# Putting softmax weights into edge order: GpSimd's scatter for 84 columns, or for 54 with TensorE one-hot products for the other 30

## The chip, the cores and the metric

The kernel runs on one core of a Trainium2 chip. The metric is device microseconds (us) of one execution; the figure quoted is the median of three runs. All times below are in us unless marked ns. Engines are named as the profile names them: PE is TensorE's matmul, PEld its weight load, DVE is VectorE, ACT is ScalarE, POOL is GpSimd, SP is SyncE.

## The reference

A graph layer with N = 50,000 nodes, E = 25,000 edges, D = 128 features and H = 4 heads. `dst` is sorted, `src` is not. In the reference the softmax runs over edges with the same `src`, and the messages are summed over edges with the same `dst`:

```python
key = (x[dst] @ Wk + bk).reshape(-1, H, DH)
msg = (x[src] @ Wm + bm).reshape(-1, H, DH)
query = (x[src] @ Wq + bq).reshape(-1, H, DH) / sqrt(DH)
scores = sum(query * key, axis=2)                       # one per edge and head
e = exp(scores - segment_max(scores, src)[src])
alpha = e / segment_sum(e, src)[src] * count(src)[src]  # the softmax weights
out = segment_sum(msg * alpha, dst)
h = relu(batchnorm(out @ W1 + b1)) @ W2 + b2
y = layernorm(x + h)
```

An edge whose `src` occurs once has alpha = 1, whatever its score. So the kernel computes scores only for edges that share their `src` with another.

## The kernel before, in words

**Layout.** The 25,000 edges are padded to 25,088 = 196 tiles (`TILES`) of 128. Seven tiles make a message group (`U = 7`, `GW = 896` elements wide), so there are 28 groups. Edge number e stands in tile e // 128, place e % 128.

**Stages.** (1) DVE sorts the edges by `src` (to about 200 us in the trace). Beside it POOL gathers rows of x by indirect DMA, seven per group (L499), for groups 0 to 18 (`EARLY = 19`), and `messages(g)` turns each group on PE (seven transposes, `flip`, L1435), copies it with ACT (L611), multiplies it by Wm on PE (`wide`, L1430 and L1431) and copies it to `big` with ACT (L614). (2) The edges that share a `src` fit in at most 42 tiles of pairs (`PT = 42`, two members of a pair, `a` = 0 and 1). POOL gathers rows for them in 18 blocks; PE, ACT and DVE make scores. (3) The softmax runs on DVE over a 42 x 128 layout, in segmented scans (`forward`, `backward`). Each scan needs a carry from partition to partition: DVE stops, PE makes three small transposes in two steps (`cross`, L1494, L1495, L1499), and DVE goes on. There are four such crossings after the scores, then eight transposes back (L1564), two copies (L1197) and the semaphore `weights_ready`. (4) The weights now lie in `weight[p, a, t, h]`, an array of 84 columns (a, t) of 128 edges with 4 heads each, in `src` order. They must be put in edge order. (5) The 784 numbers per partition are read back (SP, L391), split into three bf16 parts (`split_weights`, on DVE for the first quarter, on POOL for three quarters), turned, expanded over the features, multiplied into the messages, and summed by `dst` with DVE's scan (L1294). (6) Batch norm, W2, scatter of edge results (L597), and the dense pass with the layer norm.

**Step 4 before.** A table `alpha_d` in HBM is first filled with 1.0. POOL then issues 84 indirect DMAs (L559), one for each column of `weight`; `back_i` says where each edge's four numbers go, and pads are dropped by the bounds check. After the last one has landed, POOL releases SP (`a_all`), which reads the table back in four parts; DVE waits for the first.

**What sets the order.** Each engine's program is written out by hand and runs in its own order; semaphores tie them. PE has two halves of PSUM for a message group: `PS[0]` and `PS[1]` for even groups, `PS[2]` and `PS[3]` for odd ones. `cross` uses `PS[3]`, the scores' transposes `PS[0]`, the transposes back `PS[0]` and `PS[1]`. Message groups 19 to 23 (`EARLY` to `SHADE - 1`) are gathered by POOL behind the pairs, and turned on PE only after `weights_ready`. Each message group also lets ACT issue one 896 KB DMA that writes zeros to `z_d` (L612).

Of the kernel before, what the change touches and what calls it, by code (L numbers as in the profile page):

```python
# [17 lines left out]
H = 4  # L18
# [4 lines left out]
U = 7  # L23
# [20 lines left out]
BLANK = 7  # L44
WIDE = SORT + P
# [31 lines left out]
def build(nc, x, src, dst, Wk, bk, Wm, bm, Wq, bq, W1, b1, gamma, beta, W2, b2, y):  # L77
    ctx = ExitStack()
    with ctx:
# [93 lines left out]
        spots = t1[:, 0:4 * PT]  # L173
        xin = [room[:, i * CW:(i + 1) * CW] for i in range(4)]
# [6 lines left out]
        ended = zring[:, 0:2, :]  # L181
        pair = lambda t, a: t[:, a:a + 2, :].rearrange("p a n -> p (a n)")
# [10 lines left out]

        turned_weights = [PS[n][0:96, 0:GW] for n in (0, 1, 3, 1)]
# [28 lines left out]
        ones_made, ones_out = sem("ones_made"), sem("ones_out")  # L223
        a_out, a_all = sem("a_out"), sem("a_all")
# [71 lines left out]
        def turn_in_slot(g):  # L296
            return sum(slot_of(b) == slot_of(g) for b in range(g + 1))

# [145 lines left out]
        def _(pool):  # L444
# [111 lines left out]
            with pool.Else():  # L556
                for t in range(PT):
# [4 lines left out]
                pool.wait_ge(a_out, 16 * 2 * PT)  # L562
# [3 lines left out]
            for n in range(1, 4):  # L566
                pool.wait_ge(a_in[n], 16)
                split_weights(pool, step, whole, n)
                pool.sem_inc(rest_split, 1)
# [32 lines left out]
        def _(act):  # L602
# [3 lines left out]
            def messages(g):  # L606
                p = g % 2
# [3 lines left out]
                act.activation(ringA[:, p, :], PS[2 * p][:, 0:GW], ACT.Identity).then_inc(mx_kept, 1)  # L611
                act.dma_start(nodes(z_d, g), zring[:, 0:2, :].rearrange("p a n -> p (a n)")).then_inc(zeroed, 16)  # L612
                act.wait_ge(m_made, g + 1)
                act.activation(group(big, g), PS[2 * p + 1][:, 0:GW], ACT.Identity,  # L614
                               bias=bmc[:, 0:1]).then_inc(m_kept, 1)

# [14 lines left out]
            with act.If(many > 0):  # L631
# [4 lines left out]
                act.activation(both[:, 0:H * SORT], both[:, 0:H * SORT], ACT.Exp).then_inc(soft_exp, 1)  # L636
            with act.Else():
                for k in range(BLOCKS):
# [5 lines left out]
                    if is_query(k):  # L644
                        j = k // 3
                        if j >= 2:
# [3 lines left out]
                                       bias=bqc[:, 0:1]).then_inc(q_kept, 1)  # L650
                act.wait_ge(soft_act, 1)
                act.activation(both[0:PT, 0:2 * H * P], both[0:PT, 0:2 * H * P], ACT.Exp).then_inc(soft_exp, 1)

            for g in range(EARLY, SHADE):
                messages(g)
# [95 lines left out]
        def _(dve):  # L751
# [319 lines left out]
            step.settle()  # L1071
            step(dve.scalar_tensor_tensor(back_i[:, :, :], tmp_i, float(TILES), back_i[:, :, :], ALU.mult, ALU.add))
# [8 lines left out]
            def softmax(R, W, same, paired):  # L1081
# [107 lines left out]
                if paired:  # L1189
# [6 lines left out]
                    for a in range(2):  # L1196
                        step(dve.tensor_copy(weight[:, a, :, :].rearrange("p t h -> p h t"),  # L1197
                                             PS[a][:, 0:H * P].rearrange("p (h t) -> p h t", h=H)[:, :, 0:R]))
# [7 lines left out]
            with dve.If(many > 0):  # L1206
# [24 lines left out]
                dve.wait_ge(gen_done, SORT + 1)  # L1231
                for _ in softmax(P, SORT, same2, False):
                    pass
# [192 lines left out]
        def _(pe):  # L1426
# [31 lines left out]
            def messages(g):  # L1458
                p = g % 2
                pe.wait_ge(m_in[slot_of(g)], turn_in_slot(g) * 16 * U)  # L1460
                if g >= 2:
                    pe.wait_ge(mx_kept, g - 1)
                    pe.wait_ge(m_kept, g - 1)
                flip(PS[2 * p], rows[:, slot_of(g), :]).then_inc(m_turned, 1)
                pe.wait_ge(mx_kept, g + 1)
                wide(PS[2 * p + 1], wm, ringA[:, p, :]).then_inc(m_made, 1)
# [34 lines left out]
            with pe.If(many > 0):  # L1501
# [16 lines left out]
                pe.wait_ge(weights_ready, 1)  # L1518
            asked[0] = 0
            with pe.Else():  # L1520
# [37 lines left out]
                for back in (False, True, False, True):  # L1558
                    cross(PT, H, back)
                pe.wait_ge(soft_pe, asked[0] + 1)  # L1560
                for a in range(2):
                    for h in range(H):
                        at = (a * H + h) * P
                        last = pe.transpose(PS[a][:, h * P:h * P + PT], both[0:PT, at:at + P], ident[0:PT, 0:PT])  # L1564
                last.then_inc(soft_dve, 1)
                pe.wait_ge(weights_ready, 1)

            for g in range(EARLY, SHADE):
                messages(g)
# [145 lines left out]
```

## Time and profile before

| | before |
|---|---|
| median of 3 runs (lowest to highest) | 921.69 (920.51 to 922.77) |
| the profiled execution's own time | 920.34 |
| its span in the trace | 918.5 |
| mean granted clock of TensorE | 0.745 of full speed |
| busy: PE, DVE, ACT, POOL | 508.2, 533.1, 286.4, 651.1 |

The profile divides the span into 40 slices of 23 us. A digit is the busy share of an engine in tenths; PEclk is TensorE's granted clock in tenths of full speed:

```profile
PE   0355555555676675407000066886578877788642
DVE  2899999962111101470000079887268999999973
POOL 6677777777777776766777676755477777777773
PEclk9998556566757566557555567999779999999775
```

Slices 18 to 22 are step 4. POOL is at work there, DVE and PE are not, save for the start.

### The profile page before, as it was taken

How to read it: one execution, taken by the hardware profiler on the slowest of the kernel's cores; microseconds unless marked ns; L12 is line 12 of the kernel's file. 1: busy time of each engine (PE TensorE's matmuls, PEld its weight loads, DVE VectorE, ACT ScalarE, POOL GpSimd, SP SyncE). 2: the span in 40 equal slices, each digit the busy share in tenths (PEclk: the TensorE clock that was granted, in tenths of full speed). 3: DMA queues.
4: the chain of work that ended last, by engine and by line, in shares of the span. 5: the costliest groups of instructions: out<-in, count | busy, mean ns of one | idle time of the engine just before them, and what ended most of it. 6: DMA issues, size and time to landing. Idle time of an engine off the chain costs nothing. (4 is left out here: it accounts for less than half of the span.)

```text
span 918.5 us, 7592 instructions
## 1 busy us (share of the span) xinstructions
PE 508.2 (55%) x1872; PEld 300.3 (33%) x1872; DVE 533.1 (58%) x1537; ACT 286.4 (31%) x505; POOL 651.1 (71%) x703
## 2 busy tenths in 40 slices
PE   0355555555676675407000066886578877788642
PEld 0122222233454453304000042443545555455310
DVE  2899999962111101470000079887268999999973
ACT  0122222112101111003100022665436776666652
POOL 6677777777777776766777676755477777777773
PEclk9998556566757566557555567999779999999775
DMA  1344444433111112118100144654359999999952
GB/s 45 103 137 162 140 162 138 157 106 117 53 51 55 52 54 46 52 46 311 52 2 2 19 112 115 179 170 130 101 183 342 410 393 379 378 378 387 379 193 87
DMA packets 48941, 146.40 MB, mean 159 GB/s; under 512 B 18335, under 2 KB 26248, under 8 KB 48889
## 3 DMA queue, kind: packets, MB, share of 16 engines
q1 hardware_dynamic: 21992, 67.84, 21.3%
q10 hardware_dynamic: 7632, 47.71, 13.1%
q0 software_dynamic: 19264, 30.28, 11.4%
q8 instruction: 18, 0.29, 0.1%
q14 instruction: 35, 0.28, 0.1%
HBM read 84.73 MB, written 64.93 MB: 163 GB/s over the span
## 5 line engine op out<-in xcount | busy, mean ns | idle before, releaser
L597 POOL DMA_INDIRECT z_d<-big,out_i x196 | 192.3, 981 | 72.4 <-issue 61.9
L499 POOL DMA_INDIRECT rows<-in_x,src_i x189 | 191.4, 1013 | 68.9 <-issue 57.0
L499 POOL DMA_INDIRECT rows<-in_x,pair_i x126 | 118.9, 944 | 41.5 <-issue 41.0
L1435 PE MATMUL ps<-ident,rows 128*128 128x128 f32 x322 | 68.4, 378 | 103.5 <-DMA rows<-in_x,src_i 61.8
L559 POOL DMA_INDIRECT alpha_d<-gs,back_i x84 | 81.7, 972 | 31.3 <-issue 31.3
L1435 PEld LDWEIGHTS ps<-ident,rows 128*128 128x128 f32 x322 | 53.6, 195 | 144.7 <-DMA rows<-in_x,src_i 70.7
L717 ACT ACTIVATE room<-room,lnsm 128x128 f32<-128x128 f32 x208 | 82.4, 481 | 2.2 <-DVE lnsm L1404 2.2
L1396 DVE TENSOR_TENSOR room<-room,ps 128x512 f32<-128x512 f32 (+1 forms) x92 | 51.4, 613 | 33.8 <-PE ps L1676 33.7
L1676 PE MATMUL ps<-rows,ident 128*128 128x512 f32 (+1 forms) x114 | 57.2, 590 | 17.6 <-DMA rows<-z_d 17.6
L320 DVE CAST room<-sc 128x224 bf16<-128x224 f32 x1 | 0.4, 386 | 112.1 <-DMA sc<-alpha_d 112.1
L1430 PE MATMUL ps<-ringA,wm 128*128 128x512 f32 x56 | 49.5, 981 | 28.4 <-ACT ringA L611 25.9
L1371 DVE BATCH_NORM_STATS2 lnst<-room 128x6 f32<-128x128 f32 x322 | 64.6, 278 | 0.8
L581 POOL TENSOR_TENSOR zring<-ringB,room 128x896 f32<-128x896 f32 x21 | 39.6, 1885 | 30.4 <-DVE ringB L1294 23.0
L1264 DVE SCALAR_TENSOR_TENSOR ringB<-ps,bkc,zring 128x896 f32<-128x896 f32 x12 | 13.8, 1150 | 80.9 <-PE ps L1431 80.9
L1663 PE MATMUL ps<-w,ringA 128*128 128x128 f32 x378 | 59.4, 305 | 0.0
L1663 PEld LDWEIGHTS ps<-w,ringA 128*128 128x128 f32 x378 | 58.1, 218 | 1.8
L1600 PE MATMUL ps<-identb,room 128*96 128x128 bf16 x28 | 3.6, 314 | 93.1 <-DVEq L1274 92.1
L611 ACT ACTIVATE ringA<-ps 128x896 f32<-128x896 f32 x24 | 22.0, 916 | 94.5 <-PE ps L1435 94.5
L1672 PE MATMUL ps<-flags 96*128 96x512 bf16 (+1 forms) x112 | 43.9, 392 | 11.2 <-DVE room L1396 7.1
L643 ACT ACTIVATE ringA<-ps 128x896 f32<-128x896 f32 x18 | 16.5, 917 | 106.3 <-PE ps L1435 106.3
L760 DVE TENSOR_TENSOR room<-room 128x256 f32<-128x256 f32 x109 | 46.4, 426 | 3.7
L614 ACT ACTIVATE big<-ps,bmc 128x896 f32<-128x896 f32 x24 | 24.2, 1007 | 74.6 <-PE ps L1431 74.6
(319 smaller groups left out, 1070.3 us busy)
## 6 DMA issues: line engine op xcount, KB each, us to landing
z_d<-zring ACTq DMA_DIRECT2D x24, 896.0 KB, 3.8
room<-in_x SPq DMA_DIRECT2D x22, 896.0 KB, 7.6
y<-room ACTq DMA_DIRECT2D x22, 896.0 KB, 6.5
rows<-z_d SPq DMA_DIRECT2D x14, 896.0 KB, 8.1
ringB<-z_d SPq DMA_DIRECT2D x7, 896.0 KB, 8.0
zring<-z_d SPq DMA_DIRECT2D x6, 896.0 KB
room<-last_d SPq DMA_DIRECT2D x21, 224.0 KB, 3.6
zring<-in_x SPq DMA_DIRECT2D x5, 896.0 KB, 7.1
```

The costliest lines, as they stand in the source:

```text
L499: pool.indirect_dma_start(out=rows[:, slot, k * D:(k + 1) * D], out_offset=None, in_=x[:, :], in_offset=column(table, t + k)).then_inc(don ...
L559: pool.indirect_dma_start(out=alpha_d[:, :], out_offset=column(back_i[:, a, :], t), in_=weight[:, a, t, :], in_offset=None, bounds_check=R ...
L597: pool.indirect_dma_start(out=z_d[:, :], out_offset=column(out_i, (GROUPS - 1 - s) * U + k), in_=group(big, GROUPS - 1 - s)[:, k * D:(k + ...
L717: ins = act.activation(row, row, ACT.Identity, bias=lnsm[:, p, 6, j:j + 1], scale=lnsm[:, p, 5, j:j + 1])
L760: step(dve.tensor_tensor(ib[:, :, 0, :], ia[:, :, 0, :], ia[:, :, 1, :], ALU.min))
L1371: step(dve.bn_stats(lnst[:, p % 4, 6 * j:6 * j + 6], xin[p % 5][:, j * D:(j + 1) * D]))
L1396: dve.tensor_tensor(xin[h][:, a:b], xin[h][:, a:b], cells[i % 4][:, 0:b - a], ALU.add).then_inc(z_used, 1)
L1430: pe.matmul(out[:, 0:512], w[:, :], data[:, 0:512], start=True, stop=True)
L1435: last = pe.transpose(out[:, k * P:(k + 1) * P], data[:, k * P:(k + 1) * P], ident[:, :])
L1663: last = pe.matmul(out[:, k * D:(k + 1) * D], ringA[:, s % 2, k * P:(k + 1) * P], w2[:, :], start=False, stop=k == b - 1)
L1672: pe.matmul(cells[i % 4][:, 0:b - a].rearrange("p (n d) -> p n d", d=D), ones16, more.unsqueeze(1).to_broadcast([96, (b - a) // D, D]), st ...
L1676: pe.matmul(cells[i % 4][:, 0:b - a], ident[:, :], zin[s % 4][:, a:b], start=False, stop=True).then_inc(z_moved, 1)
```

## The change

Step 4 is divided. POOL scatters the columns with t below 27 (`SENT = 27`, 54 columns). The other 30 columns (t = 27 to 41, a = 0 and 1) are placed by matmul. For column (a, t), DVE makes two arrays in SBUF: `spot`, 128 x 128, which has a one where an edge's place within its tile is, and `shares`, 128 x 784, which has the weight minus one of each head where the edge's tile is. PE multiplies them: `spot` (transposed) times `shares` puts each weight minus one at its place and tile, and all 30 products add up in `laid` (`PS[3]`). A column costs one `tensor_scalar` of 128 and four of 196 elements on DVE, and one matmul of 512 and one of 272 columns in f32 on PE. Both arrays have two buffers. DVE then adds `laid` to the table that comes back (`add_laid`, four parts), since what POOL did not scatter is 1.0 in it. Two small casts keep each edge's place and tile as f32 (`place`), ahead of the semaphore `tables`.

Message groups 19 to 23 are moved into the softmax on PE and ACT, between the crossings. For them PE uses `PS[2]` and `PS[1]` alone, with one more wait, and the transposes back all go to `PS[0]`.

```diff
+SENT = 27
+        place = t1[:, SORT:SORT + 4 * PT].rearrange("p (k a t) -> p k a t", k=2, a=2)
+        placed = [(a, t) for t in range(SENT, PT) for a in range(2)]
+        shares = ringB[:, :, 0:H * TILES]
+        spot = zring[:, 3, 0:2 * P].rearrange("p (i n) -> p i n", i=2)
+        laid = PS[3][:, 0:H * TILES]
+        def m_ps(g):
+            return (PS[2 * (g % 2)], PS[2 * (g % 2) + 1]) if g < EARLY else (PS[2], PS[1])
...
-                for t in range(PT):
+                for t in range(SENT):
                     for a in range(2):
...
-                pool.wait_ge(a_out, 16 * 2 * PT)
+                pool.wait_ge(a_out, 16 * 2 * SENT)
...
             for n in range(1, 4):
-                pool.wait_ge(a_in[n], 16)
+                pool.wait_ge(laid_added, n + 1)
                 split_weights(pool, step, whole, n)
...
+            step(dve.tensor_copy(place[:, 0], tmp_i))
+            step(dve.tensor_copy(place[:, 1], back_i[:, :, :]))
+            step.settle()
...
-            dve.wait_ge(a_in[0], 16)
+            dve.wait_ge(ones_out, 16)
+            step(dve.tensor_scalar(weight[:, :, SENT:PT, :], weight[:, :, SENT:PT, :], -1.0, None, ALU.add))
+            step.settle()
+            for i, (a, t) in enumerate(placed):
+                if i >= 2:
+                    dve.wait_ge(spread_used, i - 1)
+                dve.tensor_scalar(spot[:, i % 2, :], cols[:, 0:P], place[:, 0, a, t:t + 1], None, ALU.is_equal)
+                for h in range(H):
+                    ins = dve.tensor_scalar(shares[:, i % 2, h * TILES:(h + 1) * TILES], cols[:, 0:TILES],
+                                            place[:, 1, a, t:t + 1], weight[:, a, t, h:h + 1], ALU.is_equal, ALU.mult)
+                ins.then_inc(spread_made, 1)
+            def add_laid(n):
+                dve.wait_ge(a_in[n], 16)
+                v = whole[:, n * U:(n + 1) * U, 0:U * H].rearrange("p g (t h) -> p g t h", h=H)
+                dve.tensor_tensor(v, v, laid.rearrange("p (h g t) -> p g t h", h=H, t=U)[:, n * U:(n + 1) * U],
+                                  ALU.add).then_inc(laid_added, 1)
+            dve.wait_ge(spread_used, len(placed))
+            add_laid(0)
+            add_laid(1)
+            dve.wait_ge(laid_added, 1)
             split_weights(dve, step, whole, 0)
             dve.sem_inc(at_split, 1)
+            add_laid(2)
+            add_laid(3)
...
+            for i in range(len(placed)):
+                pe.wait_ge(spread_made, i + 1)
+                for a, b in ((0, 512), (512, H * TILES)):
+                    last = pe.matmul(laid[:, a:b], spot[:, i % 2, :], shares[:, i % 2, a:b], start=i == 0,
+                                     stop=i == len(placed) - 1)
+                last.then_inc(spread_used, 1)
```

**PE inside the softmax.** Here stands PE's program before, from the transposes of the scores (`gs`) to the transposes back. The crossings read `room`.

```order
L1555 MATMUL ps<-ident,gs 42x128 x8
L1494 MATMUL ps<-ident,room 4x42
L1495 MATMUL ps<-ident,room 4x42
L1499 MATMUL ps<-ident,room 42x4
L1494 MATMUL ps<-ident,room 4x42
L1495 MATMUL ps<-ident,room 4x42
L1499 MATMUL ps<-ident,room 42x4
```

And here the same place in the changed program (`rows` is a gathered group, `ringA` its turned form):

```order
L1611 MATMUL ps<-ident,gs 42x128 x8
L1481 MATMUL ps<-ident,rows 128x128 x7
L1548 MATMUL ps<-ident,room 4x42
L1549 MATMUL ps<-ident,room 4x42
L1553 MATMUL ps<-ident,room 42x4
L1476 MATMUL ps<-ringA,wm 128x512
L1477 MATMUL ps<-ringA,wm 128x384
L1481 MATMUL ps<-ident,rows 128x128 x7
L1548 MATMUL ps<-ident,room 4x42
L1549 MATMUL ps<-ident,room 4x42
L1553 MATMUL ps<-ident,room 42x4
```

Group 19's transposes moved ahead of the first crossing, and its product with Wm, with group 20's transposes behind it, between the first and the second. The later gaps hold groups 20 to 22 in the same way.

**DVE after the softmax.** Before, DVE goes from the weights' copies (`gs<-ps`) straight to the split of the table that was read back (`sc`):

```order
L1191 TENSOR_TENSOR room<-room 42x512
L1197 COPY gs<-ps 128x4x42 x2
L1236 UNCONDITIONAL_BRANCH
L320 CAST room<-sc 128x7x32
L322 TENSOR_TENSOR sc<-sc,room 128x224
```

In the changed program the placing stands between them. `zring` is `spot` and `ringB` is `shares`; of 30 such pairs of rows two are shown:

```order
L1219 COPY gs<-ps 128x4x42 x2
L1260 UNCONDITIONAL_BRANCH
L1297 TENSOR_SCALAR gs<-gs 128x2x60
L1302 TENSOR_SCALAR zring<-cols,room 128x128
L1304 TENSOR_SCALAR ringB<-cols,room,gs 128x196 x4
L1302 TENSOR_SCALAR zring<-cols,room 128x128
L1304 TENSOR_SCALAR ringB<-cols,room,gs 128x196 x4
```

150 instructions of DVE moved in where it had none.

## Rows read from the trace of the kernel before

**Rows 1.** Stretches of the span: busy time (instructions), granted clock, DMA share, GB/s.
```profile
365.00:415.00 50.00, 14.16 (x68) 9.64 (x67) 30.59 (x81) 1.97 (x2) 34.29 (x36) 0.57 0.17 47
415.00:437.00 22.00, 15.95 (x55) 9.25 (x55) 0.00 (x0) 8.57 (x10) 16.16 (x17) 0.82 0.88 335
460.00:525.00 65.00, 0.00 (x0) 0.00 (x0) 0.00 (x0) 0.00 (x0) 48.00 (x50) 0.50 0.03 2
```
**Rows 2.** Timeline of POOL: the first and the last of 84 scatters.
```profile
415.97 1.01 POOL L559 DMA_INDIRECT alpha_d<-gs,back_i  x1 [6.01 <-issue]
...
521.96 0.97 POOL L559 DMA_INDIRECT alpha_d<-gs,back_i  x1 [0.30 <-issue]
```
**Rows 3.** Timeline from the read-back to the first expansion that needs all parts.
```profile
524.24 2.20 SPq L391 DMA_DIRECT2D sc<-alpha_d  x4
526.90 0.39 DVE L320 CAST room<-sc 128x224 bf16<-128x224 f32 x1 [112.05 <-DMA sc<-alpha_d]
527.79 0.37 POOL L320 CAST room<-sc 128x224 bf16<-128x224 f32 x1 [4.86 <-DMA sc<-alpha_d]
...
534.95 0.98 PE L1600 MATMUL ps<-identb,room 128*96 128x128 bf16 x7 [1.06 <-ACT room L674]
```
**Rows 4.** Timeline around `tables` and the start of the pairs' gathers.
```profile
202.11 0.25 DVE L1070 TENSOR_SCALAR back_i<-back_i 128x84 int32<-128x84 int32 x1
...
220.74 1.75 PE L1435 MATMUL ps<-ident,rows 128*128 128x128 f32 x7 [0.81 <-DVEq L1247]
...
222.76 0.94 POOL L499 DMA_INDIRECT rows<-in_x,pair_i  x1 [0.50 <-PE ps L1435]
```
**Rows 5.** Timeline of PE in the softmax: idle time in brackets.
```profile
385.90 0.19 PE L1499 MATMUL ps<-ident,room 4*42 4x4 f32 x1 [0.65 <-DVEq L1111]
390.83 0.23 PE L1494 MATMUL ps<-ident,room 42*4 42x42 f32 x1 [4.74 <-DVEq L1099]
...
398.79 0.23 PE L1494 MATMUL ps<-ident,room 42*4 42x42 f32 x1 [6.82 <-DVEq L1099]
...
412.99 0.33 PE L1564 MATMUL ps<-ident,room 42*128 42x42 f32 x1 [7.36 <-DVEq L1193]
```
**Rows 6.** Timeline of PE: group 19 at the low clock, group 20 at the high one.
```profile
418.02 2.08 PE L1430 MATMUL ps<-ringA,wm 128*128 128x512 f32 x2 [1.00 <-ACT ringA L611]
419.89 1.49 PE L1431 MATMUL ps<-ringA,wm 128*128 128x384 f32 x2
421.17 1.70 PE L1435 MATMUL ps<-ident,rows 128*128 128x128 f32 x7
423.88 1.13 PE L1430 MATMUL ps<-ringA,wm 128*128 128x512 f32 x2 [1.01 <-ACT ringA L611]
424.84 0.81 PE L1431 MATMUL ps<-ringA,wm 128*128 128x384 f32 x2
```
**Rows 7.** Timeline of DVE: `tensor_scalar` with one and with two scalars per partition.
```profile
196.17 0.24 DVE L1054 TENSOR_SCALAR room<-cols,room 128x42 f32<-128x42 f32 x1
704.33 1.43 DVE L1409 TENSOR_SCALAR room<-room,lnsm 128x128 f32<-128x128 f32 x5
761.06 1.37 DVE L1409 TENSOR_SCALAR room<-room,lnsm 128x128 f32<-128x128 f32 x5
```
**Rows 8.** Timeline of POOL's indirect DMAs beside DVE work.
```profile
166.47 1.69 POOL L499 DMA_INDIRECT rows<-in_x,src_i  x1 [0.30 <-issue]
...
704.22 0.97 POOL L597 DMA_INDIRECT z_d<-big,out_i  x1 [0.30 <-issue]
...
761.97 1.05 POOL L597 DMA_INDIRECT z_d<-big,out_i  x1 [0.30 <-issue]
```
**Rows 9.** POOL's busy time (instructions) by stretch: L499 alone, then L597 alone.
```profile
27.00:205.00 178.00, 137.18 (x133) 0.72 0.41 140
222.00:345.00 123.00, 92.72 (x99) 0.64 0.18 53
...
690.00:835.00 145.00, 110.69 (x113) 0.93 1.00 380
```

More of the change, by code:

```diff
@@ L604, in _, with turned_message @@
             act.wait_ge(consts2, 1)
-            def messages(g):
-                p = g % 2
+            def turned_message(g):
                 act.wait_ge(m_turned, g + 1)
@@ L636, in _ @@
                 act.activation(both[:, 0:H * SORT], both[:, 0:H * SORT], ACT.Exp).then_inc(soft_exp, 1)
+                for g in range(EARLY, SHADE):
+                    messages(g)
             with act.Else():
@@ L650, in _ @@
                                        bias=bqc[:, 0:1]).then_inc(q_kept, 1)
+                messages(EARLY)
+                turned_message(EARLY + 1)
                 act.wait_ge(soft_act, 1)
                 act.activation(both[0:PT, 0:2 * H * P], both[0:PT, 0:2 * H * P], ACT.Exp).then_inc(soft_exp, 1)
-            for g in range(EARLY, SHADE):
-                messages(g)
+                made_message(EARLY + 1)
+                for g in range(EARLY + 2, SHADE):
+                    messages(g)
             act.activation(bn[:, 9:10], epsc[:, 0:1], ACT.Sqrt)
@@ L1231, in _ @@
                 dve.wait_ge(gen_done, SORT + 1)
+                step(dve.memset(place[:, 1], -1.0))
                 for _ in softmax(P, SORT, same2, False):
@@ L1518, in _ @@
                 pe.wait_ge(weights_ready, 1)
+                for g in range(EARLY, SHADE):
+                    messages(g)
             asked[0] = 0
@@ L1557, in _ @@
                 last.then_inc(soft_dve, 1)
-                for back in (False, True, False, True):
-                    cross(PT, H, back)
+                turn_message(EARLY)
+                cross(PT, H, False)
+                make_message(EARLY)
+                turn_message(EARLY + 1)
+                cross(PT, H, True)
+                make_message(EARLY + 1)
+                turn_message(EARLY + 2)
+                cross(PT, H, False)
+                make_message(EARLY + 2)
+                cross(PT, H, True)
+                messages(EARLY + 3)
                 pe.wait_ge(soft_pe, asked[0] + 1)
@@ L1563, in _ @@
                         at = (a * H + h) * P
-                        last = pe.transpose(PS[a][:, h * P:h * P + PT], both[0:PT, at:at + P], ident[0:PT, 0:PT])
+                        last = pe.transpose(PS[0][:, at:at + PT], both[0:PT, at:at + P], ident[0:PT, 0:PT])
                 last.then_inc(soft_dve, 1)
-                pe.wait_ge(weights_ready, 1)
-            for g in range(EARLY, SHADE):
-                messages(g)
+                messages(EARLY + 4)
+            for i in range(len(placed)):
[4 more added lines that the diff above has]
+                last.then_inc(spread_used, 1)
             def expand(g):
@@ L1596, in turn_weights @@
                     pe.wait_ge(at_split, 1)
+                if n == 2:
+                    pe.wait_ge(laid_added, 4)
                 if n == 3:
```

28 lines of the change are left out of this document (20 added, 8 removed).

## The prediction, made before the changed kernel ran

> **What bounds the kernel now.** I read the page's busy slices first: from slice 18 to 22 only POOL works, though its total of 651 us is no bound elsewhere. The stretches show it in numbers: from 460 to 525 DVE, PE and ACT have no instruction at all, DMA is 3% busy, and POOL issues one scatter after another [rows 1]. The timeline of POOL then gives their pace: 84 scatters, the first at 415.97 and the last at 521.96, so 83 steps of 105.99 / 83 = 1.277 us (0.97 busy, 0.30 issue) [rows 2]. What waits is DVE: it was idle 112.05 us before the table came back, and everything that follows starts from there [rows 3]. From the last scatter's start to DVE's first split is 526.90 - 521.96 = 4.94 us of landing, SP's issue and the read. That stretch is serial, so a scatter taken out there is worth its whole step, until something else ends later.
>
> **Removed: 30 scatters.** 30 x 1.277 = 38.3 us off POOL. With no other cost the last scatter would start at 483.7 and DVE's split at 488.6.
>
> **Added: 30 columns on DVE and PE, beside POOL.** PE's price has rows at both levels of its clock [rows 6]. At the low one (1.2 GHz) the f32 matmul of 512 columns takes 419.89 - 418.02 = 1.87 us and that of 384 takes 1.49; 272 columns are 272/384 of that, 1.06; together 2.9 us a column. At the high one (2.4 GHz) it is 0.96 + 0.81 x 272/384 = 1.53 us. The clock rose after PE had worked nearly without a pause from 415 to 423.9, and group 20 ran at the high level; over 415 to 437 it was 0.82 [rows 1, 6]. Placing keeps PE busier than that did. I take three columns low and 27 high. For DVE no row has 196 elements with two scalars; the nearest are five of 128 in 1.37 to 1.43 us, about 0.26 each [rows 7]. The 68 elements more cost between nothing (0.26) and their full share of the length (0.26 x 196/128 = 0.40); I take 0.31, near the 128-element row, so 1.25 for four of them. `spot` with one scalar adds some 0.2, by the 0.24 of the 42-element one [rows 7]. DVE needs 1.4 to 1.5 us a column, PE 1.53; with two buffers they alternate, and with the signals between I take 1.65. PE is free for this once group 23 is done: the transposes back come at 412.99 [rows 5], some 1 us long, then the seven transposes of group 23 (1.7), ACT's copy (PE idle for 1.00) and the product with Wm (3.4) [rows 6], 7 to 7.5 us at the low clock, so 420.5. End: 420.5 + 3 x 2.9 + 27 x 1.65 = 473.8. That is 15 us ahead of 488.6, so the placing costs nothing as long as POOL covers it. Its bounds: 420.5 + 30 x 1.53 = 466, and 420.5 + 30 x 2.9 = 507.5 if the clock never rises. The latter ends 19 us behind POOL.
>
> **Moved: groups 19 to 23.** They were already off the path (PE and ACT did them while POOL scattered), so the move wins nothing by itself; it frees PE for the placing. What it can cost is a crossing that comes late, because DVE then stands still. The first gap is 390.83 - 386.09 = 4.74 us [rows 5]. In it PE must do group 19's product and group 20's transposes, which at the low clock took 418.02 to 422.87 = 4.85 us [rows 6]: 0.1 to 0.2 us late. The second gap is 6.82 us for the same work, the last before the transposes back is 7.36 us [rows 5] and must hold seven transposes (1.7), ACT's copy (about 1) and a product (3.4), 6.1 with little to spare. I take +0.15; the bounds are 0 and +3 (each of three gaps late by one us). The rows gathered for these groups are there in time: POOL makes its 36 gathers from 365 on, in front of the softmax's end [rows 1].
>
> **Two casts ahead of `tables`.** DVE's 84-element conversion takes 0.25 us [rows 4]; two, partly overlapped, with their wait make +0.35. It is on the path: POOL's third block of pairs waited 0.50 us on PE's transposes, which waited on DVE [rows 4], and from there POOL runs without a break to the last pair. Bounds 0 and +0.6.
>
> **The join.** DVE must add two parts before its split. The second lands when POOL started at 527.79, so DVE's split begins about 1.2 us late. But the path goes on through POOL's three splits: PE's last `turn_weights` waited until 534.95 for ACT and POOL [rows 3]. POOL's first split now waits for the second add, some 0.35 us (128 x 196, one operand in PSUM), and the rest follows. With more DVE work beside it, +0.5; bounds +0.3 and +1.3.
>
> **POOL beside a busy DVE.** Before, the scatters ran with DVE idle. Now DVE runs groups of five `tensor_scalar` in SBUF for some 50 us, and the two engines can disturb each other. The trace bounds it. An indirect gather took 92.72/99 = 0.937 us with DVE nearly idle and 137.18/133 = 1.031 us beside the sort [rows 9], +0.094. In the dense pass, where DVE makes such groups of five, 113 scatters took 110.69/113 = 0.980, against 0.97 [rows 2, 9]. The nearest rows by far are the scatter of 704.22, over which such a group lay from 704.33 on: it took 0.97; and that of 761.97, 1.05 [rows 7, 8]. The worst row is 1.69, under a dense run without scalars per partition [rows 8]. For the 39 scatters of 50 us I take +0.02 each, +0.8; with the sort's excess it is +3.7, with the worst row's (+0.72 on each of 25) +18.
>
> The Trainium skill's page "SBUF — State Buffer", section "SBUF: two separate sides", says that GpSimd and a VectorE instruction that uses two ports (f32 `tensor_scalar` from SBUF to SBUF among them) hold a pair of ports exclusively, so that GpSimd cannot write descriptors until VectorE is done. The worst row behaves like that; the scatter of 704.22, which ended in the middle of a group of five, does not.
>
> **Sum.** -38.3 + 0.15 + 0.35 + 0.5 + 0.8 = -36.5. The profiled execution took 920.34 (918.5 of span and 1.8 around it), so 883.8; the median of the runs shown is 921.69, 1.35 higher, so I forecast 885.2. After the join nothing changes in what is issued, and the shift carries to the end.
>
> **The rivals.**
> - *POOL falls into step with DVE.* If each group of five holds POOL until DVE pauses, POOL makes one scatter per column, 1.65 us instead of 1.277, while placing lasts: 50 x (1 - 1.277/1.65) = 11.3 us lost instead of 0.8, giving 896. For it: the gather of 1.69 us [rows 8]. Against it: the scatter of 704.22. By the skill's rule on the shared ports (same page and section) this is what would happen.
> - *The clock stays low.* PE ends at 507.5 instead of POOL at 488.6 (with its other costs 489.9): 18 us lost, giving 903. For it: 0.50 to 0.57 in the stretches where PE is idle or scattered [rows 1]. Against it: 0.82 in 415 to 437, with less work on PE than now.
> - *Small costs add up.* Late crossings (+3), the sort's excess on POOL (+3.7), the join (+1.3): 6.9 us over my sum, 892.
> - *Slower.* The place is the wait of DVE for the last product. It decides over POOL once a column costs more than (526.9 - 420.5)/30 = 3.55 us. If DVE and PE did not overlap at all and the clock stayed low, a column would cost 1.5 + 2.9 = 4.4 us; end 552.5, some 26 us later than the split of before: 947. Against it: two buffers of each array, and both conditions at once.
>
> **How the numbers follow.** Forecast (882.5 to 888) 0.72, small costs (888 to 893) 0.11, POOL in step (893 to 899) 0.09, clock low (899 to 908) 0.05, slower 0.02, and 0.01 for no change through a mishap of another kind. The range 882 to 898 leaves out the low clock, the slower case, the upper fifth of the rival on POOL and a little below 882, some 0.13 together. A measurement of this kernel tells 0.3%, or 2.8 us, from no change. Faster 0.97, same 0.01, slower 0.02.
>
> **What would show it.** Right: 54 scatters of about 0.98 us with steps of 1.28 to 1.30; PE's matmuls of 272 columns ending some 15 us before the read-back; granted clock near full from about 430 to 470; DVE idle before the read-back for about 15 us instead of 112; crossings within 0.3 us of their old places. Wrong: scatters of 1.2 us or more while DVE places; DVE waiting on PE when the table is back; a first split more than 2 us behind its landing.

## The result and the profile after

The kernel after took 881.19 us (median of 4, 878.27 to 884.85) against 921.72 of the kernel before on the same chip (median of 4, 920.51 to 922.77): ratio 0.9565, 95% interval 0.9541 to 0.9589. That is 40.5 us faster. The forecast was 885.2, a gain of 36.5, and its range began at 882. So the direction was right, the gain came out 4 us larger than forecast, and the time lies 0.8 us below the range.

POOL's scatters and the placing stand side by side as the prediction laid them out. From the page of the kernel after, two of its groups of instructions (busy us, mean ns | idle before, releaser):

```profile
L569 POOL DMA_INDIRECT alpha_d<-gs,back_i x54 | 52.7, 975 | 23.5 <-issue 23.5
L1636 PE MATMUL ps<-ringB,zring 128*128 128x512 f32 (+1 forms) x120 | 47.0, 518 | 0.9 <-DVE ringB L1304 0.3
```

And from its timeline POOL's first and last scatter, the read-back and the join:

```profile
418.35 1.01 POOL L569 DMA_INDIRECT alpha_d<-gs,back_i  x1 [7.39 <-issue]
...
486.18 0.97 POOL L569 DMA_INDIRECT alpha_d<-gs,back_i  x1 [0.30 <-issue]
...
488.46 2.20 SPq L401 DMA_DIRECT2D sc<-alpha_d  x4
491.25 0.36 DVE L1311 TENSOR_TENSOR sc<-sc,ps 128x196 f32<-128x196 f32 x1 [23.50 <-DMA sc<-alpha_d]
492.09 0.36 DVE L1311 TENSOR_TENSOR sc<-sc,ps 128x196 f32<-128x196 f32 x1 [0.49 <-DMA sc<-alpha_d]
492.37 0.38 DVE L330 CAST room<-sc 128x224 bf16<-128x224 f32 x1
492.52 0.37 POOL L330 CAST room<-sc 128x224 bf16<-128x224 f32 x1 [5.37 <-DVE sc L1311]
...
494.22 0.95 PE L1671 MATMUL ps<-identb,room 128*96 128x128 bf16 x7 [24.84 <-DVEq L1318]
```

Set this beside [rows 2, 3]. The serial run of scatters is 486.18 - 418.35 = 67.83 us long, 53 steps of 1.28; it was 105.99, 83 steps. DVE's idle time ahead of the table is 23.50 us and no longer 112.05, and what ends it is still the table. So TensorE's placing is hidden and POOL still sets this stretch. The first split starts 34.5 us earlier than before, the last instruction 42. Between the two lies what the forecast lacks.

Stretches of the kernel after (busy time and instructions of PE, PEld, DVE, ACT, POOL; granted clock; DMA share; GB/s):

```profile
415.00:437.00 22.00, 19.84 (x58) 9.70 (x59) 18.11 (x60) 3.86 (x5) 14.39 (x15) 0.92 0.56 211
437.00:470.00 33.00, 31.94 (x82) 13.57 (x81) 29.18 (x97) 0.00 (x0) 25.08 (x27) 1.00 0.03 2
470.00:490.00 20.00, 0.00 (x0) 0.00 (x0) 0.00 (x0) 0.00 (x0) 13.20 (x14) 0.57 0.04 4
```

Its timeline has the first two columns of the placing on PE, straight behind the last message product, and the last column (the profile counts four matmuls a column):

```profile
420.21 1.49 PE L1477 MATMUL ps<-ringA,wm 128*128 128x384 f32 x2
421.49 2.94 PE L1636 MATMUL ps<-ringB,zring 128*128 128x512 f32 x8
...
467.80 1.58 PE L1636 MATMUL ps<-ringB,zring 128*128 128x512 f32 x4
```

Where [rows 1] had empty engines, PE and DVE are now busy nearly without a pause until 469.4, and the granted clock is 1.00 (2.4 GHz). Placing took 469.38 - 421.49 = 47.9 us, 1.60 a column. After it PE does nothing for 25 us and the clock falls again (0.57).

### The profile page after: what moved, and what is told of

Same layout as the page of the kernel before. It is cut to its first block and busy times, and to the rows that moved or that the text cites. A ratio compares the mean times of both kernels' runs of the same rounds, so it can differ in the third digit from the quotient of the medians.

```text
span 876.5 us, 7934 instructions
## 1 busy us (share of the span) xinstructions
PE 562.2 (64%) x1992; PEld 323.9 (37%) x1992; DVE 580.3 (66%) x1694; ACT 286.5 (33%) x505; POOL 622.5 (71%) x673
## 5 line engine op out<-in xcount | busy, mean ns | idle before, releaser
L1476 PE MATMUL ps<-ringA,wm 128*128 128x512 f32 x56 | 53.3, 1052 | 25.1 <-ACT ringA L620 22.6
L569 POOL DMA_INDIRECT alpha_d<-gs,back_i x54 | 52.7, 975 | 23.5 <-issue 23.5
L779 DVE TENSOR_TENSOR room<-room 128x256 f32<-128x256 f32 x109 | 46.4, 426 | 3.7
L1636 PE MATMUL ps<-ringB,zring 128*128 128x512 f32 (+1 forms) x120 | 47.0, 518 | 0.9 <-DVE ringB L1304 0.3
L780 DVE TENSOR_TENSOR room<-room 128x256 f32<-128x256 f32 x109 | 45.8, 420 | 0.0
```

The source lines that it names most:

```text
L569: pool.indirect_dma_start(out=alpha_d[:, :], out_offset=column(back_i[:, a, :], t), in_=weight[:, a, t, :], in_offset=None, bounds_check=R ...
L779: step(dve.tensor_tensor(ib[:, :, 0, :], ia[:, :, 0, :], ia[:, :, 1, :], ALU.min))
L1476: pe.matmul(out[:, 0:512], w[:, :], data[:, 0:512], start=True, stop=True)
L1636: last = pe.matmul(laid[:, a:b], spot[:, i % 2, :], shares[:, i % 2, a:b], start=i == 0, stop=i == len(placed) - 1)
```

## The experiments

Eighteen further runs were made: sixteen kernels, and both kernels again. Each verdict on time has a few microseconds of scatter in it (the executions of one kernel differ by 2 to 7 us), so beside the medians I compare stretches of the traces, where a step of POOL repeats within 0.02 us.

**1. Is the surplus real, and does TensorE's clock explain it?** Both kernels again, and both with products that nobody reads while TensorE waits for the table:

```diff
+            for _ in range(24):      # 92 in the kernel before
+                pe.matmul(PS[0][:, 0:512], ident[:, :], ringA[:, 1, 0:512], start=True, stop=True)
             turn_weights(0)
```

> The kernel before, unchanged, for a second trace. Theory C (clock): the stretch from the read-back of the table to the end varies with where TensorE's clock rises; here again some 392 us as in the first trace if the clock rises as late as it did (13 us after TensorE's work resumed), less if it rises sooner. Rival S (structural): 392 us whatever the clock. Ratio 1.00.

> The changed kernel, unchanged, for a second trace; 878 to 885 us. Theory C: the first trace was a lucky draw (878.27, the lowest of four); a run near 882 will show 3 to 4 us more behind the read-back than the 386 us of the first trace, with the clock low in more of the group loop, and the same 54 scatters of 0.97 us. Rival S: 386 us behind the read-back again, and the difference between runs lies elsewhere.

> The kernel before, with 92 matmuls of 128 x 512 f32 into an unused part of PSUM while TensorE waits for the table (from 437 to about 526 us), their results unused. Theory C: TensorE starts the turning of the weights at its high clock, and the stretch behind the read-back gets 3 to 6 us shorter: ratio 0.9935 to 0.997. Rival S (the gain behind the join comes from the change's other edits): ratio 1.000. If the matmuls run past the read-back, slower by what they run over.

> The changed kernel, with 24 such matmuls between the placing's end (469 us) and the table's return (494 us), their results unused. Theory C: 1 to 4 us less than the changed kernel's median of 881, and its runs lie closer together. Rival S: the changed kernel's time, 881, with the same spread.

Measured: before again 922.04, ratio 1.0009 (0.9989 to 1.0029); after again 880.28, ratio 0.9558 (0.9538 to 0.9578); before warmed 921.05, 1.0001 (0.9980 to 1.0022); after warmed 880.64, 0.9563 (0.9543 to 0.9583). The surplus over the forecast repeats: the kernel after gains 40.8 us again, where 36.5 was forecast. In the warmed kernel after, the idle products do what they should: the first turn of the weights took 0.59 us, as against 0.95 for the same seven products above, and the median did not move. Timeline of the warmed kernel after, PE:

```profile
470.73 20.76 PE L1689 MATMUL ps<-ringA,ident 128*128 128x512 f32 x48
493.28 0.59 PE L1671 MATMUL ps<-identb,room 128*96 128x128 bf16 x7 [1.78 <-DVEq L1318]
```

In the warmed kernel before they miss their place. The 92 products end 10.5 us ahead of the turn, and the turn takes 0.98 us, as it does unwarmed (0.95, at 528.76 in the kernel before). Timeline of the warmed kernel before, PE:

```profile
442.46 79.21 PE L1618 MATMUL ps<-ringA,ident 128*128 128x512 f32 x184 [1.19 <-ACT big L614]
532.16 0.98 PE L1600 MATMUL ps<-identb,room 128*96 128x128 bf16 x7 [10.49 <-DVEq L1274]
```

So this run says nothing on what a clock that is high at the table's return would give the kernel before. That the surplus is not such a clock rests on `after_warm`, which gains nothing by it, and on where the surplus sits.

**Where the surplus sits.** Six traced executions of kernels with all 84 scatters and six of kernels with 54 and the placing (the two kernels, their repetitions, the warmed ones, and those with memsets or the move alone that follow). Means, us, from the timelines:

| stretch | 84 scatters | 54 and placing | difference |
|---|---|---|---|
| start to first scatter | 418.19 (415.97 to 420.35) | 418.49 (417.74 to 419.57) | +0.3 |
| first to last scatter | 105.98 | 67.81 | -38.2 |
| last scatter to fourth read-back | 3.92 | 3.92 | 0 |
| read-back to first scan | 7.14 (7.00 to 7.49) | 8.36 (7.68 to 8.67) | +1.2 |
| first to 28th scan | 101.75 (100.84 to 102.82) | 99.88 (97.99 to 100.75) | -1.9 |
| 28th scan to first `z_d` scatter | 13.09 | 12.77 | -0.3 |
| first to second `z_d` scatter | 5.05 (5.04 to 5.06) | 2.98 (2.98 to 2.99) | -2.1 |
| from there to the end | 264.0 | 264.3 | +0.3 |
| span | 919.1 | 878.5 | -40.6 |

One row is sharp: a single step of POOL, 5.05 us in one sort of kernel and 2.98 in the other. Timeline of POOL in the kernel before:

```profile
649.11 1.12 POOL L597 DMA_INDIRECT z_d<-big,out_i  x1 [9.29 <-DVE big L1343]
654.16 0.99 POOL L597 DMA_INDIRECT z_d<-big,out_i  x1 [3.93 <-issue]
655.46 0.97 POOL L597 DMA_INDIRECT z_d<-big,out_i  x1 [0.30 <-issue]
```

The same three scatters in the timeline of the kernel after:

```profile
609.63 1.12 POOL L607 DMA_INDIRECT z_d<-big,out_i  x1 [8.84 <-DVE big L1389]
612.60 0.99 POOL L607 DMA_INDIRECT z_d<-big,out_i  x1 [1.86 <-DVE big L1389]
613.90 0.97 POOL L607 DMA_INDIRECT z_d<-big,out_i  x1 [0.31 <-issue]
```

DVE's work on the data of the second scatter, in the kernel before and in the kernel after:

```profile
650.73 1.02 DVE L1343 TENSOR_TENSOR big<-ps,restw 128x384 f32<-128x384 f32 x2
611.24 1.02 DVE L1389 TENSOR_TENSOR big<-ps,restw 128x384 f32<-128x384 f32 x2
```

In the kernel after, DVE is done at 612.26 and the second scatter starts 0.34 us later. In the kernel before, "issue" stands in the bracket: DVE was done at 651.75, and POOL started 2.4 us later for no reason that the profile shows. The difference is the stall, 2.07 us. From there POOL scatters serially to the last block, and the stretch from there to the end is as long in both sorts (264.0 and 264.3), so the 2.1 us go to the end in full.

The rows between the read-back and the first `z_d` scatter have to be read together. The fourth scan starts 21.41 us behind the fourth read-back with 84 scatters and 21.48 with 54 and placing (means of the same traces): of the 1.2 us by which the first scan is late, 0.1 is left there. Over the whole stretch to the first `z_d` scatter the difference is 1.2 - 1.9 - 0.3 = -1.0.

**2. One part of the change at a time, and the step's cause.** The scatters cut without any placing, so that the other 30 columns keep the table's 1.0 instead of their weights; the move alone; and 30 memsets ahead of POOL's scatters, to push its program back. The fourth kernel splits the columns 48 to 36.

```diff
 only_sent, on the kernel before
-                for t in range(PT):
+                for t in range(27):
...
-                pool.wait_ge(a_out, 16 * 2 * PT)
+                pool.wait_ge(a_out, 16 * 2 * 27)
 only_move, on the kernel after: all 84 scattered, casts, placing and join taken out
-                for t in range(SENT):
+                for t in range(PT):
...
 after_pad30, on the kernel after (before_pad90, after_pad90: 90 of them)
             for g in range(EARLY, SHADE):
                 fetch_messages(g)
+            for i in range(30):
+                pool.memset(spare[:, i:i + 1], 0.0)
 sent24, on the kernel after (sent23, sent22 likewise)
-SENT = 27
+SENT = 24
```

> The kernel after, with 30 one-column memsets of a tile that nobody reads put on POOL where it idles ahead of the first scatter. They take POOL's program back to its old length: the second z_d scatter is again the 545th instruction, as before the change, and not the 515th. The computation is whole. Theory P (position): between the first two z_d scatters POOL waits 3.9 us in the kernel before and 1.9 us in the kernel after because of where this instruction stands in POOL's program. Then the step from the first to the second z_d scatter is 5.05 us again instead of 2.97, and the time is 880.3 + 2.1 = 882.4. Theory D (data): the longer wait comes from what the other engines do there in the kernel before; the step stays 2.97 and the time 880.3. The memsets themselves end before the softmax weights come and cost nothing by both.

> The kernel before with its loop of scatters cut to 54 columns. The 30 other columns are left out altogether: nobody places them, so their softmax weights are those of blank edges. No placing on TensorE, no casts, no join; the message groups stay behind the softmax. The removal alone. By the prediction's sum it saves 30 x 1.277 = 38.3 us: 921.4 - 38.3 = 883.1. Theory P adds 2.1 us, since here too the second z_d scatter is the 515th instruction of POOL: step 2.97, time 881.0. If a further 1 to 2 us fall away behind the read-back that have nothing to do with the placing (the stretch from the fourth read-back's issue to the end is 392.7 before and 387 after), the time is 879 to 880, and the placing with its join costs about 1 us.

> The kernel before with message groups 19 to 23 put inside the softmax and the softmax's transposes in one PSUM tile, as in the kernel after, and all 84 columns scattered by GpSimd: no placing, no join. The computation is whole. By the prediction's sum the move costs 0.15 us and hands nothing to the end, since POOL's serial scatters set it: 921.4 +- 0.5. Theory P: the second z_d scatter stays the 545th instruction, so its step stays 5.05. Rival M: the earlier messages let something behind the read-back start earlier (TensorE and ScalarE have been done for 80 us), and the stretch from the fourth read-back's issue to the end is 390 to 391 instead of 392.7: 919.5.

> The kernel after with 48 columns scattered and 36 placed instead of 54 and 30. The computation is whole. TensorE's and VectorE's placing ends about 17 us before the read-back with 30 columns; 6 more at 1.63 us are 9.8 us and 6 scatters fewer take POOL's end 7.7 us forward, so the placing ends at the read-back. The sum: 880.3 - 7.7 = 872.6, if the placing is just hidden; if placing runs slower than in the kernel after, up to 1 us more. Theory P: the second z_d scatter is the 509th instruction here; a step other than 2.97 us would show that a few places suffice to move the stall in or out.

Measured: `after_pad30` 881.52, ratio 0.957 (0.9542 to 0.9598); `only_sent` 880.36, 0.9566 (0.9539 to 0.9592); `only_move` 920.47, 0.9989 (0.9972 to 1.0005); `sent24` 873.55, 0.9488 (0.9460 to 0.9516). `only_move` is at its forecast: the move alone gives nothing that can be told from zero, and its step is 5.05. `only_sent` gives as much as the whole change, 41.4 us, and its step is 2.98. So the shorter step comes with the cut of the scatters, not with the placing, and placing and join together cost too little for the medians to show. `sent24` was forecast at 872.6 and is 0.95 us over it. POOL's timeline in `only_move`:

```profile
649.75 1.12 POOL L607 DMA_INDIRECT z_d<-big,out_i  x1 [8.84 <-DVE big L1363]
654.81 0.99 POOL L607 DMA_INDIRECT z_d<-big,out_i  x1 [3.93 <-issue]
```

And in `only_sent`:

```profile
614.26 1.12 POOL L597 DMA_INDIRECT z_d<-big,out_i  x1 [9.17 <-DVE big L1343]
617.25 1.00 POOL L597 DMA_INDIRECT z_d<-big,out_i  x1 [1.86 <-DVE big L1343]
```

`after_pad30` kept 2.98, against theory P, that the stall comes from where the scatter stands in POOL's program. But a memset is shorter in the program than a scatter, so the memsets went in again with 90.

**3. The step's cause, second attempt, and the balance.**

> The kernel after with 90 one-column memsets of a tile nobody reads on POOL, in its idle time ahead of the first scatter (35 ns each by the run with 30 of them). In the compiled program a scatter takes three instruction words and a memset one, so 90 of them, not 30, stand for 30 scatters: the second z_d scatter is word 1107 of POOL's program again, as in the kernel before; it was word 1017 in the kernel after and 1047 with 30 memsets. The computation is whole. Theory P (position in the program): the step from the first to the second z_d scatter goes from 2.98 back to 5.05 us, and the time is about 2.1 us above that of the kernel after: 883. Theory N (number of transfers that POOL has issued before, 30 more in the kernel before): no step but 2.98, time 880.9.

> The kernel before with the same 90 memsets in the same idle time. The second z_d scatter is word 1197 of POOL's program instead of 1107, with the same number of transfers issued before it. The computation is whole. Theory P: the stall leaves this place and the step falls from 5.05 to 2.98 us: 921.4 - 2.1 = 919.3, unless a stall comes up at another place. Theory N: 5.05 and 921.4.

> The kernel after with 46 columns scattered and 38 placed. The computation is whole. With 48 and 36 (873.55 us) the last placing product ended at about 481.3 and the read-back released the first add at 484.9: 3.6 us of slack. Two more columns placed move the one end 3.3 us later and the other 2.6 us earlier, so the join waits 2.2 us for the placing: -2.6 + 2.2 = -0.3 us, 873.2. This is the point from which TensorE and VectorE set the join. If placing has hidden slack (its rate is VectorE's five operations of 1.6 us in all a column), up to 1 us less.

> The kernel after with 44 columns scattered and 40 placed: past the balance. The computation is whole. The placing's end moves 3.3 us later than with 38 and sets the join alone: 873.2 + 3.3 = 876.5. A time at or under 873 would say that the join does not wait for the placing as the sum has it.

Measured: `after_pad90` 881.01, ratio 0.9551 (0.9535 to 0.9567), step 2.98; `before_pad90` 920.00, 0.9979 (0.9969 to 0.9990), step 5.04. Both say no to theory P: the position in the program does not make the stall. (`before_pad90` is 0.2% under the kernel before, with the same step; 90 idle memsets should not do that, and I don't explain it. The same runs' bounds show how far a difference of 1 to 2 us between medians can be trusted.) `sent23` 872.87, 0.9468 (0.9455 to 0.9482), and `sent22` 877.62, 0.9523 (0.9510 to 0.9537): forecasts were 873.2 and 876.5. (The trace of `sent22` is of its fastest execution, 873.96.) Timeline of `sent23` at the join:

```profile
478.38 2.20 SPq L401 DMA_DIRECT2D sc<-alpha_d  x4
483.10 0.63 DVE L1311 TENSOR_TENSOR sc<-sc,ps 128x196 f32<-128x196 f32 x2 [1.68 <-PE ps L1636]
```

And of `sent22`:

```profile
475.13 2.20 SPq L401 DMA_DIRECT2D sc<-alpha_d  x4
485.92 0.63 DVE L1311 TENSOR_TENSOR sc<-sc,ps 128x196 f32<-128x196 f32 x2 [1.68 <-PE ps L1636]
```

The releaser of the first add has changed from the table to PE. With the table's usual 2.79 us from issue (491.25 - 488.46 in the kernel after) `sent23` would have added at 481.2 and adds at 483.1; `sent22` would have added at 477.9 and adds 8 us later. In `sent24` the table still releases the first add. So the balance lies at 46 to 48 scattered columns. `sent23` beats both kernels: 8 us below the kernel after, 48.5 below the kernel before.

**4. Does the stall follow the number of scatters, and is the move needed?** The kernel before with 82, 80 and 70 columns scattered and the others left out (single traced runs), and the kernel after with the messages behind the softmax:

```diff
 no_move, on the kernel after
-                turn_message(EARLY)
-                cross(PT, H, False)
-                make_message(EARLY)
...
+                for back in (False, True, False, True):
+                    cross(PT, H, back)
...
+            for g in range(EARLY, SHADE):
+                messages(g)
+            pe.wait_ge(m_kept, SHADE)
             for i in range(len(placed)):
...
```

> The kernel before with 82 columns scattered; the 2 others are left out. It asks only where the step of 5.05 us goes that all kernels with 84 scatters show between the first two z_d scatters and all with 54 or fewer don't. Theory N (POOL does a piece of work of about 2.1 us after a certain number of transfers, and it is the 408th executed one in the kernel before): the long step moves with the number, so that the fourth z_d scatter comes 3.4 us after the third instead of 1.28, and the first step is 2.98. Theory L (the length of the run of scatters before, or the 106 us it takes, decides, and only the first step can be long): first step 5.05 or 2.98, no other step long.

> The same with 80 columns scattered and 4 left out. Theory N: the long step is that from the fifth to the sixth z_d scatter, 3.4 us. Theory L: the first or none.

> The same with 70 columns scattered and 14 left out. Theory N: the long step would be that from the 15th to the 16th z_d scatter; since the kernel with 54 scatters shows no long step anywhere among its 196, N in this plain form already has that against it. Theory L: the first step is 5.05 if the limit lies under 70 scatters and 2.98 if it lies above.

> The kernel after without the move: message groups 19 to 23 stay behind the softmax, and the placing of the 30 columns begins on TensorE when the last of them is kept. The computation is whole. In the kernel before the last message was kept 21.8 us after the first scatter; 30 columns at 1.62 us end 48.6 us later, at 70.4 us after the first scatter, and the first add is released 72.9 us after it in the kernel after. So the placing still ends 2.5 us before the read-back and the time is that of the kernel after, 880.9 +- 1. Rival: VectorE or TensorE at its low clock places at 1.9 us a column there and the join waits 6 us: 887.

Measured: 915.71, 914.60 and 902.78 for the three. The first step is 2.98 with 82 and with 80 scatters, and 3.42 with 70. With 82 there is a stall of 0.5 us two scatters further on, at the same number in POOL's sequence of transfers as the 2.1 us with 84. POOL's timeline of `scat82`:

```profile
645.49 1.12 POOL L597 DMA_INDIRECT z_d<-big,out_i  x1 [9.13 <-DVE big L1343]
648.48 1.00 POOL L597 DMA_INDIRECT z_d<-big,out_i  x1 [1.87 <-DVE big L1343]
649.78 0.97 POOL L597 DMA_INDIRECT z_d<-big,out_i  x1 [0.30 <-issue]
651.53 0.98 POOL L597 DMA_INDIRECT z_d<-big,out_i  x1 [0.77 <-issue]
```

The long first step of `scat70`:

```profile
632.45 1.12 POOL L597 DMA_INDIRECT z_d<-big,out_i  x1 [8.99 <-DVE big L1343]
635.87 1.00 POOL L597 DMA_INDIRECT z_d<-big,out_i  x1 [2.31 <-DVE big L1343]
```

With 80 no scatter there is late, nor with 54, 46 or 44. With 48 (`sent24`) the third `z_d` scatter is late by 0.14 us:

```profile
609.79 0.97 POOL L607 DMA_INDIRECT z_d<-big,out_i  x1 [0.44 <-issue]
```

So theory N (a piece of work after a certain number of transfers) fails in its plain form, and theory L (a limit on the length of the run of scatters) has no single limit between 54 and 84 either. What stands: two scatters fewer already take 1.6 of the 2.1 us away, and smaller stalls come and go with no order in the number. A run of fewer scatters is also a shorter one, and no run here tells the number from the time.

`no_move`: 881.69, ratio 0.9568 (0.9550 to 0.9586), as forecast. Timeline, DVE at its join:

```profile
492.07 0.36 DVE L1307 TENSOR_TENSOR sc<-sc,ps 128x196 f32<-128x196 f32 x1 [3.06 <-DMA sc<-alpha_d]
```

The wait ahead of the add is 3.06 us instead of 23.50, still ended by the table. So with 30 placed columns the move buys nothing. It is what makes room for more: a column handed over makes the table 1.28 us earlier and the placing's end 1.6 us later, 2.9 us of the wait together. One more column would use up these 3 us, while with the move the wait of 23.50 held eight. This is by the sum: no run has 46 and 38 without the move.

**5. Distance from the branch.** The memsets of 2 and 3 stood ahead of the branch that leads to the scatters. Two single runs with memsets behind it, where POOL waits for the first scan. They are to tell theory B, that the distance from the branch makes the stall, from theory C, that the number of scatters does:

```diff
...
+            for i in range(60):      # 90 in the kernel after
+                pool.memset(spare[:, i:i + 1], 0.0)
             for g in range(BLANK, GROUPS):
                 pool.wait_ge(run_sums, g + 1)
```

> The kernel before with 60 one-column memsets on POOL behind the scatters, where it waits 4.7 us for the first scan. The memsets ahead of the scatters left the step of 5.05 us between the first two z_d scatters alone, but they stand ahead of the branch that leads to the scatters too. The computation is whole. Theory B (distance in the program from that branch): the step changes, most likely to 2.98 us. Theory C (the number of scatters issued, whatever else stands in the program): it stays 5.05.

> The kernel after with 90 memsets at the same place, which stand for the instruction words of the 30 scatters that it lacks, now behind the branch. They take 3.2 us of a wait of 3 to 4.5 us. The computation is whole. Theory B: the step between the first two z_d scatters is 5.05 us as in the kernel before. Theory C: 2.98.

Measured: 919.96 with a step of 5.04, and 880.52 with 2.99. Theory B fails as well. All six kernels with 84 scatters show 5.04 to 5.06, all with 54 or fewer 2.97 to 2.99, whatever else was put into POOL's program. What matters is how many scatters run, or for how long; by which mechanism stays open.

## Why the prediction missed, step by step

- *Removed scatters, -38.3.* Measured -38.2 by the traces, at the same step of 1.28. Right.
- *Placing.* 47.9 us from 421.49, end at 469.4, where I had 473.8; the column took 1.60 instead of 1.65. It was hidden, by 22 us. Right, and the clock rose sooner: the first two columns took 2.94 us together, the price of the high level, straight behind a product at the low one. One row was misread: five `tensor_scalar` in 1.37 to 1.43 us [rows 7] are 0.27 to 0.29 each and not 0.26. It changed nothing, as the placing was hidden.
- *Moved groups, +0.15.* The first crossing after a product came 393.38 - 388.67 = 4.71 us after the one before it ended, as against 4.74 in [rows 5]; the last gap was 7.37 against 7.36. Nothing was late: 0. `only_move` and `no_move` say the same from both sides.
- *Two casts, +0.35.* The start of the first scatter varies by 4.4 us from run to run, too much to see this term. The two traces show it where it arises: from the second 84-element conversion to the operation behind it DVE took 202.39 - 202.11 = 0.28 us before, and takes 203.65 - 203.07 = 0.58 in the kernel after, +0.3. Timelines of DVE, first the kernel before, then the kernel after:

```profile
202.39 0.25 DVE L1072 SCALAR_TENSOR_TENSOR back_i<-room,back_i 128x84 int32<-128x84 int32 x1
203.07 0.20 DVE L1089 TENSOR_SCALAR back_i<-back_i 128x84 int32<-128x84 int32 x1
203.65 0.24 DVE L1094 SCALAR_TENSOR_TENSOR back_i<-room,back_i 128x84 int32<-128x84 int32 x1
```

  That it goes to the end in full is not shown. The prediction said that POOL runs without a break from there to the last pair; the kernel before has one break, of 3.21 us at 349.25.
- *The join, +0.5.* Right on the path that it named. PE's last turn of the weights, which waits for POOL's third split, came 534.95 - 524.24 = 10.71 us behind the first read-back [rows 3] and now comes 499.73 - 488.46 = 11.27 behind it, +0.56. Timeline of the kernel after:

```profile
499.73 0.84 PE L1671 MATMUL ps<-identb,room 128*96 128x128 bf16 x7 [0.38 <-POOLq L579]
```

  The first scan is late by more, 1.2 us, as DVE makes two adds ahead of its split, but by the fourth scan 0.1 of it is left.
- *POOL beside a busy DVE, +0.8.* Mis-sized: 53 steps took 67.83 us, where 53 of 1.277 are 67.7, so +0.1, and it is within the -38.2 above. 54 scatters had 975 ns on the mean, as against 972 with DVE idle. The rival that POOL falls into step with DVE forecast one scatter per 1.65 us, and none was near it.

  The Trainium skill's rule of exclusive ports ("SBUF — State Buffer", section "SBUF: two separate sides") as I applied it, with the ports held over a whole group of five, gave the same 1.65 us, and this trace does not bear that out: the groups of f32 `tensor_scalar` ran from SBUF to SBUF for 50 us, and the longest of the 54 scatters took 1.07.
- *"After the join nothing changes in what is issued, and the shift carries to the end."* This is the step that failed. What is issued is indeed the same, but the last 264 us start from a step of POOL that was 2.1 us longer than its data needed, and that stall went away with the scatters. The sum has no term for it. The row with 3.93 us of idle time ended by "issue" stands in the trace of the kernel before; the prediction rests on no row between the join and the dense pass, and did not look there.

The sum by the table: -38.2 for the scatters, +0.3 ahead of them, -1.0 from the read-back to the first `z_d` scatter with the join in it, -2.1 for the stall and +0.3 behind it make -40.7; measured -40.6. Of the 4 us that the forecast lacked, the stall is 2.1 and the disturbance of POOL that did not come is 0.7; the rest is of the size by which executions differ. (A sum of the prediction is off too: its small costs together are 2.85 + 2.9 + 0.8 = 6.6 us over its own, and not 6.9. Nothing rests on it.)

**What stays open.** From the read-back to the first `z_d` scatter the kernels with 84 scatters took 121.3 to 123.2 us, those with 54 and placing 119.5 to 121.7, `only_sent` 121.9 and `no_move` 122.4. So the -1.0 is no effect of the change that these traces could show. The lowest value, of the kernel after, has in it the clock at which the products behind the first scans ran. The kernel before, timeline of PE:

```profile
537.65 2.02 PE L1430 MATMUL ps<-ringB,w 128*128 128x512 f32 x2
539.46 1.49 PE L1431 MATMUL ps<-ringB,w 128*128 128x384 f32 x2
```

And the kernel after, half as long or little more:

```profile
501.97 1.08 PE L1476 MATMUL ps<-ringB,w 128*128 128x512 f32 x2
502.89 0.81 PE L1477 MATMUL ps<-ringB,w 128*128 128x384 f32 x2
```

But the repetition of the kernel after had these two at 2.02 and 1.49 again, in an execution of 880.09 us, against 878.27 of this one. I can't tell this part from the differences between executions of one kernel. The mechanism of the 2.1 us stall is open too. Its position in the program is ruled out. That it goes when 30 scatters go is shown in every kernel with the placing, and in `only_sent` without it. Whether their number or their duration decides is not.

## What to carry to other kernels

Read the idle time ahead of a serial stretch even where it lies far behind the change: where the bracket says "issue" and the data was ready earlier, that time is not anchored to anything you have read, and it can come or go with an edit elsewhere. When work is split between two engines, price both per unit (here 1.28 and 1.6 us) and move the border until the wait's releaser changes; 54 to 30 left 8 us that 46 to 38 took. Price an edit by running each half alone: here the cut alone gave as much as the whole change and the move alone nothing that can be told from zero, though by the sum it is the move that allows the better border.

## What the runs showed of the hardware

- GpSimd's indirect DMAs were not slowed by five f32 `tensor_scalar` of VectorE back to back for 48 us: 975 ns each against 972 with VectorE idle.
- GpSimd had a stall of 2.07 us, the same within 0.02 us in six kernels with 84 scatters ahead of it, 0.5 us with 82 (two scatters later), 0.4 with 70, 0.14 with 48 (one scatter later), and none with 80, 54, 46 and 44; those with 82, 80 and 70 are single runs. Memsets ahead of the scatters (30, 90) or behind them (60, 90) did not move it.
- A one-column memset of GpSimd took 35 ns in a row of 30 (1.06 us in all).
- Keeping TensorE at 2.4 GHz through a wait of 20 us by products that nobody reads (granted clock 1.00 from 470 to 492 us, where it was 0.57 from 470 to 490) made the seven products right behind it 0.59 us instead of 0.95, and changed the kernel's time by less than its runs differ. The same products ending 10.5 us ahead of the turn left it at 0.98.
